# A fused attention and FFN kernel on one core: the end in two token halves, three reordered steps near the start, FFN weights scaled on GpSimd

## The chip, the cores and the metric

One core of a Trainium2 chip runs the whole program. The metric is the device time of one execution in microseconds (us). Three executions of the kernel before took 569.95, 570.26 and 571.47 us; the median is 570.26 us. The profile is of one further execution.

## The reference

The input x has 4 sequences of 512 tokens with 128 features. It is layer-normalised to xn, and then

```
out = x + attention(xn) + ffn(xn)
```

Attention has 16 query heads in 4 groups; the 4 heads of a group share one key and one value head, all of 64 features. Queries and keys are RMS-normalised per head and rotated (all positions but the first), scores are q.k, the softmax runs over 512 keys, and the 16 head outputs are multiplied by Wo (1024 to 128). The FFN is three blocks of two linear layers with a residual around each block. Each weight is a 4-bit integer, scaled as `(q / 7.5 - 1) * scale` with one scale per 16 inputs, plus a product of two thin LoRA matrices; between the layers stand a layer norm and an exact GELU. Everything is float32.

## The kernel before

The program is written engine by engine with explicit semaphores: five instruction streams (SP for DMA issues, GpSimd, ScalarE, TensorE, VectorE), each in a fixed order, waiting on each other's counters. Nothing is scheduled at run time.

The work is cut into 16 *groups* n = 4b + g (sequence b, key group g), and each group into 16 *slots* s. A slot belongs to one head (s // 4) and one block of 128 keys (s % 4). TensorE's `body` (L902 to L914) does in each slot, in this order:

- `score_tile` (L737): two matmuls of 512 columns give scores of 128 keys by 512 queries; a float32 value is split in a rounded high part and a low rest, both in the type fp32r, so that single-pass matmuls keep the accuracy. ScalarE then takes the exponential.
- `max_tile` (L699): one matmul of a *later* group, 128 queries by 512 keys, of which VectorE's `reduce_max` (L972) takes the row maximum. The maxima must be known before the group's scores, since they are subtracted inside the score matmul as a 65th row of `q_hi`. Two PSUM banks alternate, so the matmul of tile i waits until the maximum of tile i - 2 is taken. In group 1 the slots 5, 6 and 7 do two tiles each (`MAX_TWICE_1`), to catch up.
- `pv_tile` (L758): four plain float32 matmuls (two passes each, so eight records) of probabilities with values, for the head whose exponentials are done; a column of ones in the values gives the softmax sum. VectorE's `normalise` (L978) divides.
- then small jobs in a shared pair of PSUM banks, `scratch_ps` (L863 to L900): projections (`proj`), transposes of rotated heads (`turn`), of normalised outputs (`out_turn`) and of the maxima (`maxrow`), the output projection (`out`), the FFN matmuls, and the transpose of the summed result to token rows (`final`). The uses alternate strictly between the two banks in the order of the tables `SCRATCH` (L45) and, for group 0, `GROUP_0` (L56); a use waits until its bank's previous use has been read (`begin`, L673).

A `turn` is read twice: ScalarE rounds the high parts (`round_hi`, L518), then VectorE subtracts them to get the low parts (`split`, L958), and only VectorE's last read frees the bank. A `maxrow` is read by ScalarE alone (`copy_max`, L532), and SP then issues a DMA that places it in `q_hi` (`place_max`, L357).

GpSimd does the rotation of group m in `rotate` (L446): five wide tensor operations and one power; it waits for `ss_ready`, the sums of squares that VectorE makes in `sum_squares` (L953). Between rotations it does the small powers of the layer norms.

In group 0, VectorE follows an order written out by hand (L1075 to L1123). It takes the maxima of group 0 there, scales the dequantised FFN weights in two halves of 128x384 (`scale_weights`, L1079) between them, and does the sums for rotation 2 after the last maximum (L1102).

The attention output of four head groups is summed feature-major in `y_t` together with the FFN result; `final` transposes it to token rows and adds it to `out_tok`, which holds x. For sequences 0 to 2 this happens in group 0 of the next sequence. For the last one it happens behind the loop, where four scratch uses `epi[0]` to `epi[3]` follow each other (L919 to L929 on TensorE, L667 on ScalarE, L1198 to L1203 on VectorE, L409 on SP): the transpose of the head pair 0 of the last group, the four PV tiles of the last head, three matmuls of 512 columns for pair 0, the transpose of pair 1, its rounding on ScalarE and the rest on VectorE, three more matmuls, the sum into `y_t`, the transpose of `y_t`, the sum with x, one DMA of 256 KB.

## Time and profile before

| | |
|---|---|
| median of three executions | 570.26 us |
| profiled execution | 570.16 us, of it the span from first to last instruction 568.4 us |
| mean granted TensorE clock | 0.994 |
| TensorE matmul busy | 545.3 us, 96% of the span, 3690 instructions |
| VectorE / ScalarE / GpSimd busy | 385.2 (68%) / 323.1 (57%) / 282.6 us (50%) |
| chain of work that ended last | TensorE 91%, VectorE 6%, ScalarE 1%, DMA 1% |

The page of the profile gives the busy time of each engine and, as a chain, the work that ended last, followed back through what released each step. Matmuls are pipelined: the record of one reaches beyond the start of the next, so the pace is read from start to start, and not from durations. The timeline view lists instructions in order of time, joined where like ones follow each other (x4), with the idle time of the engine in brackets and what ended it. Line numbers (L717) are those of the kernel before.

### The profile page before, as it was taken

The numbers are of one execution on the slowest core, as the hardware profiler recorded it, in microseconds if no ns is written. First come the engines' busy times: TensorE is split into PE (matmuls) and PEld (weight loads), VectorE is DVE, ScalarE is ACT, GpSimd is POOL, SyncE is SP. The second block draws the span as 40 slices with busy tenths as digits, with TensorE's granted clock in tenths as the row PEclk, the third lists the DMA queues.
The fourth block names the chain that finished last, engine by engine and source line by source line (L and its number), as shares of the span: only waits on it lengthen the run. The fifth ranks groups of instructions, "written<-read, shape, count | busy, mean of one in ns | idle before, by whom it ended". The sixth has DMA issues, their size and how long they took to land.

```text
span 568.4 us, 9719 instructions
## 1 busy us (share of the span) xinstructions
PE 545.3 (96%) x3690; PEld 488.1 (86%) x3690; DVE 385.2 (68%) x778; ACT 323.1 (57%) x623; POOL 282.6 (50%) x171
## 2 busy tenths in 40 slices
PE   3899899999999999999999999999999999999995
PEld 2557789898999989899899989999899988989894
DVE  6996787677766777776667677666566777675322
ACT  4657466566575646657554755756455664636341
POOL 4697936739175472927457390845638192000000
PEclk9989999999999999999999999999999999999998
DMA  8021220000001000100001010110001000010000
GB/s 206 21 58 33 58 42 2 20 18 20 20 8 32 19 20 20 38 20 1 19 20 38 20 20 19 24 29 6 20 19 39 20 20 20 6 33 1 20 1 18
DMA packets 11150, 15.25 MB, mean 27 GB/s; under 512 B 1408, under 2 KB 8352, under 8 KB 11104
## 3 DMA queue, kind: packets, MB, share of 16 engines
q1 hardware_dynamic: 11104, 14.63, 11.3%
q8 instruction: 30, 0.49, 0.4%
q14 instruction: 16, 0.13, 0.1%
HBM read 5.05 MB, written 1.05 MB: 11 GB/s over the span
## 4 chain that ended last, share of the span: by engine, by line
PE 91%; DVE 6%; ACT 1%; issue 1%; DMA 1%; POOL 0%; DVEq 0%; POOLq 0%
PE pv_ps L768 37%; PE score_ps L754 10%; PE score_ps L755 10%; PE max_ps L709 10%; PE scratch_ps L682 8%; PE scratch_ps L885 2%; PE scratch_ps L688 2%; PE scratch_ps L896 2%; PE scratch_ps L690 2%; PE scratch_ps L789 2%; PE scratch_ps L689 2%; PE scratch_ps L791 1%; PE scratch_ps L790 1%; PE max_ps L717 1%; DVE neg_max L975 1%
## 5 line engine op out<-in xcount | busy, mean ns | idle before, releaser
L768 PEld LDWEIGHTS pv_ps<-v_one,probs 128*128 128x128 f32 x2048 | 267.6, 191 | 22.3 <-issue 1.3
L768 PE MATMUL pv_ps<-v_one,probs 128*128 128x65 f32 x2048 | 256.2, 268 | 0.0
L975 DVE TENSOR_REDUCE neg_max<-max_ps 128x1 f32<-128x512 f32 x256 | 173.1, 686 | 71.9 <-PE max_ps L709 66.3
L546 ACT ACTIVATE probs<-score_ps 128x512 f32<-128x512 f32 x256 | 152.3, 595 | 120.8 <-PE score_ps L755 117.0
L754 PE MATMUL score_ps<-q_split,k_hi 128*128 128x512 f32 x256 | 121.0, 472 | 0.0
L755 PE MATMUL score_ps<-q_hi,k_lo 65*128 65x512 f32 x256 | 101.2, 395 | 0.0
L709 PE MATMUL max_ps<-k_hi,q_split 128*128 128x512 f32 x237 | 93.8, 400 | 1.7 <-DVE neg_max L975 1.7
L453 POOL TENSOR_TENSOR rotated<-raw 128x1280 f32<-128x1280 f32 x12 | 27.9, 2322 | 109.0 <-ACT v_one L512 109.0
L968 DVE TENSOR_TENSOR q_split<-scratch_ps,q_hi 64x512 fp32r<-64x512 f32 x62 | 42.8, 690 | 19.5 <-ACT q_hi L526 18.9
L709 PEld LDWEIGHTS max_ps<-k_hi,q_split 128*128 128x128 f32 x237 | 44.7, 190 | 12.7 <-DVE neg_max L975 2.7
L461 POOL TENSOR_TENSOR rms_rs<-sum_eps,minus_half 128x20 f32<-128x20 f32 x15 | 53.1, 3543 | 1.2
L754 PEld LDWEIGHTS score_ps<-q_split,k_hi 128*128 128x128 f32 x256 | 48.8, 191 | 4.7 <-issue 3.8
L515 ACT ACTIVATE raw<-scratch_ps 128x320 f32<-128x320 f32 x64 | 28.0, 437 | 43.3 <-PE scratch_ps L690 43.3
L755 PEld LDWEIGHTS score_ps<-q_hi,k_lo 65*128 65x128 f32 x256 | 49.0, 191 | 3.7 <-issue 2.9
L455 POOL TENSOR_TENSOR crossed<-raw,sin_w 128x640 f32<-128x640 f32 x30 | 46.5, 1572 | 1.5 <-DVE rotated L1056 1.5
L526 ACT ACTIVATE q_hi<-scratch_ps 64x512 fp32r<-64x512 f32 x60 | 35.6, 593 | 15.6 <-PE scratch_ps L682 13.3
L459 POOL TENSOR_TENSOR rotated<-raw,cos_w 128x1280 f32<-128x1280 f32 x15 | 43.8, 2917 | 0.0
L462 POOL TENSOR_TENSOR rotated<-rotated,crossed 128x1280 f32<-128x1280 f32 x15 | 43.7, 2913 | 0.0
L471 POOL TENSOR_TENSOR f_var<-f_mv,ln_eps 128x4 f32<-128x4 f32 x12 | 2.4, 203 | 77.7 <-DVE f_mv L1143 77.7
L465 POOL TENSOR_TENSOR rotated<-rotated,rms_rs 128x1280 f32<-128x1280 f32 x15 | 35.0, 2333 | 1.2
L1000 DVE TENSOR_TENSOR o_lo<-scratch_ps,o_hi 128x512 fp32r<-128x512 f32 x32 | 22.0, 688 | 19.7 <-ACT o_hi L530 19.7
L682 PE MATMUL scratch_ps<-ident,rotated 128*128 128x128 f32 x188 | 28.4, 274 | 2.9 <-DVE q_split L968 1.3
(117 smaller groups left out, 652.5 us busy)
## 6 DMA issues: line engine op xcount, KB each, us to landing
q_split<-q_hi SPq DMA_DIRECT2D x32, 256.0 KB, 3.0
out_tok<-x SPq DMA_DIRECT2D x5, 256.0 KB, 3.4
out<-out_tok SPq DMA_DIRECT2D x4, 256.0 KB, 3.5
xn_t<-w_proj SPq DMA_DIRECT2D x1, 576.0 KB, 7.4
h<-x SPq DMA_DIRECT2D x2, 256.0 KB, 4.2
o_tok<-wo SPq DMA_DIRECT2D x1, 512.0 KB, 3.3
q_hi<-max_row SPq DMA_DIRECT2D x31, 4.0 KB
o_tok<-qweights SPq DMA_DIRECT2D x1, 384.0 KB, 5.7
```

The costliest lines, as they stand in the source:

```text
L455: nc.gpsimd.tensor_tensor(halves(crossed[:])[:, :, :, s, :], halves(r[:])[:, :, :, 1 - s, :], halves(sin_w[:])[:, :, :, s, :], ALU.mult).t ...
L459: nc.gpsimd.tensor_tensor(dst[:], r[:], cos_w[:], ALU.mult).then_inc(pool_step, 1)
L461: nc.gpsimd.tensor_tensor(rms_rs[:], sum_eps[:], minus_half[:], ALU.pow).then_inc(pool_step, 1)
L462: nc.gpsimd.tensor_tensor(dst[:], dst[:], crossed[:], ALU.add).then_inc(pool_step, 1)
L546: nc.scalar.activation(probs[s // NT % 2][:, s % NT, :], score_ps[s % 2][:], ACT.Exp).then_inc(exp_done, 1)
L682: last = nc.tensor.transpose(ps[:, c * P:(c + 1) * P], tiles(c), ident[:])
L709: nc.tensor.matmul(max_ps[s % 2][:], q_split[slot][:, s // NT, (s % NT) * P:(s % NT + 1) * P], k_hi[slot][:], start=True, stop=True).then_ ...
L754: nc.tensor.matmul(score_ps[s % 2][:], k_hi[g][:, keys], q_split[g][:, hd, :], start=True, stop=False)
L755: nc.tensor.matmul(score_ps[s % 2][:], k_lo[g][0:65, keys], q_hi[g][0:65, hd, :], start=False, stop=True).then_inc(score_full, 1)
L768: last = nc.tensor.matmul(pv_ps[hd % 2][:, c * 65:(c + 1) * 65], probs[hd % 2][:, kc, c * P:(c + 1) * P], v_one[slot][:, kc, :], start=(kc ...
L968: last = nc.vector.tensor_tensor(q_split[slot][64:128, head, :], ps[64 * k:64 * k + 64, :], q_hi[slot][0:64, head, :].bitcast(F32), ALU.su ...
L975: nc.vector.tensor_reduce(neg_max[slot][:, s:s + 1], max_ps[s % 2][:], AX.X, ALU.max, negate=True).then_inc(max_done, 1)
```

## The change

1. **End in two token halves.** The transpose of the summed `y_t` and its addition to `out_tok` become a scratch use `final` in slot 15 of the last group. Behind the loop the last head's PV is done in two halves of 256 tokens, in two banks (`pv_ps[1]`, `score_ps[0]`). Each half is normalised, transposed, rounded and multiplied by Wo on its own, now with the tokens as the stationary operand, so that the result comes out in token rows: 24 matmuls of 128 columns in place of 6 of 512 and a transpose. Each half is added to `out_tok` and stored by its own DMA of 128 KB.
2. **Group 1's second maxima behind PV.** Where a slot has two max tiles, TensorE does the second one after the slot's PV tile.
3. **FFN weights scaled on GpSimd**, in one operation of 128x768 between rotation 1 (with the layer norm of x[1]) and rotation 2, in place of VectorE's two halves.
4. **Sums for rotation 2 sooner**: VectorE does `sum_squares(2, 0)` after the maxima of tiles 8 to 11 of group 0, ahead of 12 to 15.
5. **Row of maxima ahead of slot 14's turn**: in group 0's slot 14, the use `maxrow` comes before `turn` (2, 1), on TensorE and ScalarE, and so the two change banks.

```diff
@@ -56,7 +56,7 @@
            5: [("proj", 3, 2)], 6: [("maxrow", 0, 1), ("turn", 1, 0)], 7: [("proj", 3, 3), ("turn", 1, 1)],
            8: [("turn", 1, 2)], 9: [("xn_turn", 1)], 10: [("lora", 0)], 11: [("lora", 1)], 13: [("turn", 2, 0)],
-           14: [("turn", 2, 1), ("maxrow", 1, 0)], 15: [("turn", 2, 2)]}
+           14: [("maxrow", 1, 0), ("turn", 2, 1)], 15: [("turn", 2, 2)]}
 GROUP_0_MAX = {0: [(0, 6), (0, 7)], 2: [(0, 8), (0, 9)], 3: [(0, 10), (0, 11)], 4: [(0, 12), (0, 13)],
@@ -81,6 +81,8 @@
         elif b > 0 and g == 0:
             uses.append(("final", b - 1))
+        elif (b, g) == (B - 1, GROUPS - 1):
+            uses.append(("final", b))
     last = b == B - 1
...
@@ -406,9 +413,12 @@
 
             batches(body)
-            read(sp, epi[3])
-            sp.dma_start(out[B - 1].rearrange("(t p) d -> p t d", p=P), out_tok[:]).then_inc(out_stored, 16)
-            sp.wait_ge(out_stored, 16 * B)
+            for part in range(2):
+                sp.wait_ge(end_rows_ready, part + 1)
+                tiles = slice(2 * part, 2 * part + 2)
+                sp.dma_start(out[B - 1].rearrange("(t p) d -> p t d", p=P)[:, tiles, :],
+                             out_tok[:, tiles, :]).then_inc(out_stored, 16)
+            sp.wait_ge(out_stored, 16 * (B + 1))
 
@@ -489,6 +499,8 @@
             rotate(1, last_two(1), 1, squares_done=True)
             next_xn(1)
+            pool.wait_ge(deq, 1)
+            nc.gpsimd.tensor_tensor(deq_w, deq_w, scale_rep, ALU.mult).then_inc(deq, 1)
             rotate(2, last_two(2), 0, squares_done=True)
@@ -660,12 +672,14 @@
                 elif s == 9:
                     square(3, [early["proj", 3, t] for t in (NT - 2, NT - 1)], 1)
-            act.wait_ge(deq, 3)
+            act.wait_ge(deq, 2)
             read(act, early["lora", 1])
             copy_h0(0)
             batches(body)
-            for pair in range(2):
-                round_o(epi[pair], pair)
+            round_o(epi[0], 0)
+            for part in range(2):
+                nc.scalar.activation(o_hi[:, 1, 2 * P * part:2 * P * (part + 1)], full(act, epi[1 + part])[:, 0:2 * P],
+                                     ACT.Copy).then_inc(o_hi_ready, 1)
 
@@ -896,20 +910,23 @@
                                      stop=True).then_inc(scratch_full[u.bank], 1)
                 elif what == "final":
-                    read(pe, scratch_at(b, 0, "out"))
+                    read(pe, scratch_at(b, g, "out"))
                     turn4(u, lambda t: y_t[:, t * P:(t + 1) * P])
 
             def body(b, g):
                 n = b * GROUPS + g
                 for s in range(SLOTS):
                     score_tile(n, g, s)
-                    for m, tile in max_tiles(b, g, s):
+                    tiles = max_tiles(b, g, s)
+                    for m, tile in tiles[0:1]:
                         max_tile(m, tile)
                     hd = s // NT - 1
                     if hd >= 0:
                         pv_tile(n * HG + hd, g, hd, s % NT)
                     else:
                         pv_tile(n * HG - 1, (g + 3) % GROUPS, HG - 1, s % NT)
+                    for m, tile in tiles[1:]:
+                        max_tile(m, tile)
                     for what, arg, u in uses_at(b, g, s):
@@ -917,16 +934,45 @@
 
             out_turn(epi[0], B * H - 2, 1, 0)
-            for c in range(NT):
-                pv_tile(B * H - 1, 3, HG - 1, c)
-            read(pe, epi[0])
-            ps = begin(epi[2])
-            out_matmuls(ps, H // 2 - 2, 0)
-            out_turn(epi[1], B * H, 1, 1)
-            read(pe, epi[1])
-            out_matmuls(ps, H // 2 - 1, 1).then_inc(scratch_full[epi[2].bank], 1)
-            read(pe, epi[2])
-            turn4(epi[3], lambda t: y_t[:, t * P:(t + 1) * P])
+            end_pv = (pv_ps[1], score_ps[0])
+            pe.wait_ge(exp_done, B * H * NT)
+            pe.wait_ge(o_ready, B * H - 2)
+            for part in range(2):
+                for c in range(2):
+                    rows = slice((2 * part + c) * P, (2 * part + c + 1) * P)
+                    for kc in range(NT):
+                        last = nc.tensor.matmul(end_pv[part][:, c * 65:(c + 1) * 65], probs[1][:, kc, rows],
+                                                v_one[GROUPS - 1][:, kc, :], start=(kc == 0), stop=(kc == NT - 1))
+                last.then_inc(end_pv_full, 1)
+
+            def end_turn(part):
+                pe.wait_ge(end_o_ready, part + 1)
+                if part == 0:
+                    pe.wait_ge(o_ready, B * H - 1)
+                ps = begin(epi[1 + part])
+                for c in range(2):
+                    last = nc.tensor.transpose(ps[:, c * P:(c + 1) * P], o_tok[1][:, 2 * part + c, P:2 * P], ident[:])
+                last.then_inc(scratch_full[epi[1 + part].bank], 1)
+
+            def end_out(pair, part):
+                read(pe, epi[0] if pair == 0 else epi[1 + part])
+                pe.wait_ge(max_done, B * H * NT)
+                chunk = H // 2 - 2 + pair
+                for c in range(2):
+                    rows = slice((2 * part + c) * P, (2 * part + c + 1) * P)
+                    ps = max_ps[part][:, c * D:(c + 1) * D]
+                    nc.tensor.matmul(ps, o_hi[:, pair, rows], w_o_hi[:, chunk, :], start=(pair == 0 and c == 0), stop=False)
+                    nc.tensor.matmul(ps, o_hi[:, pair, rows], w_o_lo[:, chunk, :], start=False, stop=False)
+                    last = nc.tensor.matmul(ps, o_lo[:, pair, rows], w_o_hi[:, chunk, :], start=False,
+                                            stop=(pair == 1 and c == 1))
+                return last
+
+            end_turn(0)
+            end_out(0, 0)
+            end_turn(1)
+            end_out(0, 1)
+            for part in range(2):
+                end_out(1, part).then_inc(end_out_full, 1)
 
@@ -1076,12 +1122,6 @@
             split(early["turn", 0, 1], 0, 0, 1)
             split(early["turn", 0, 0], 0, 0, 0)
-            def scale_weights(part):
-
-                cells = slice(part * FB * D, (part + 1) * FB * D)
-                dve.wait_ge(deq, 1)
-                nc.vector.tensor_tensor(deq_w[:, cells], deq_w[:, cells], scale_rep[:, cells], ALU.mult).then_inc(deq, 1)
-
             reduce_max(0, 4)
@@ -1093,13 +1133,11 @@
                                                q_hi[0][0:64, 2 + k, :].bitcast(F32), ALU.subtract)
             last.then_inc(early_turn_read, 1)
-            scale_weights(0)
             for s in range(8, 12):
                 reduce_max(0, s)
-            scale_weights(1)
+            sum_squares(2, 0)
             for s in range(12, 16):
                 reduce_max(0, s)
-            sum_squares(2, 0)
 
@@ -1113,7 +1151,7 @@
                     sum_squares(3, 1)
                 elif s == 11:
-                    dve.wait_ge(deq, 3)
+                    dve.wait_ge(deq, 2)
                     full(dve, early["lora", 1])
@@ -1147,7 +1185,7 @@
                         in1=h[f], op0=ALU.add, op1=ALU.add).then_inc(scratch_free[u.bank], 1)
                 elif what == "final":
-                    final_rows(u, b)
+                    final_rows(u, b if g == 0 else B)
                 elif what == "out" and g == 0:
@@ -1197,10 +1235,25 @@
             normalise(B * H - 2, HG - 2, 1)
             split_o(epi[0], 2 * B * GROUPS - 1, 0)
-            normalise(B * H - 1, HG - 1, 1)
-            split_o(epi[1], 2 * B * GROUPS, 1)
-            add_out(epi[2])
-            final_rows(epi[3], B)
+            for part, ps in enumerate((pv_ps[1], score_ps[0])):
+                tiles = slice(2 * part, 2 * part + 2)
+                dve.wait_ge(end_pv_full, part + 1)
+                pv = ps[:, 0:2 * 65].rearrange("p (c d) -> p c d", d=65)
+                nc.vector.reciprocal(inv_sum[1][:, tiles], pv[:, :, DH]).then_inc(end_inv_ready, 1)
+                dve.wait_ge(end_inv_ready, part + 1)
+                nc.vector.tensor_tensor(o_tok[1][:, tiles, 3 * DH:4 * DH], pv[:, :, 0:DH],
+                                        inv_sum[1][:, tiles].unsqueeze(2).to_broadcast([P, 2, DH]),
+                                        ALU.mult).then_inc(end_o_ready, 1)
+            for part in range(2):
+                cells = slice(2 * P * part, 2 * P * (part + 1))
+                ps = full(dve, epi[1 + part])
+                dve.wait_ge(o_hi_ready, 2 * B * GROUPS + part)
+                nc.vector.tensor_tensor(o_lo[:, 1, cells], ps[:, 0:2 * P], o_hi[:, 1, cells].bitcast(F32),
+                                        ALU.subtract).then_inc(scratch_free[epi[1 + part].bank], 1)
+            for part in range(2):
+                rows = out_tok[:, 2 * part:2 * part + 2, :].rearrange("p t d -> p (t d)")
+                dve.wait_ge(end_out_full, part + 1)
+                nc.vector.tensor_tensor(rows, max_ps[part][:, 0:2 * D], rows, ALU.add).then_inc(end_rows_ready, 1)
 
 
 def kernel(**inputs):
```

## Rows read from the trace of the kernel before

**Rows 1.** Waits of TensorE, 95 to 548 us: total us, times, longest.

```profile
PE max_ps L709 <- DVE neg_max L975: 0.4, 1, 0.4
```

**Rows 2.** Busy us per stretch and engine; granted clock, DMA share, GB/s last.

```profile
35.00:95.00 60.00, 55.26 (x355) 45.99 (x354) 47.34 (x89) 37.51 (x77) 41.06 (x28) 1.00 0.17 41
548.00:568.40 20.40, 14.56 (x104) 12.51 (x102) 6.34 (x13) 4.26 (x8) 0.00 (x0) 0.92 0.05 14
...
566.00:568.40 2.40, 0.00 (x0) 0.00 (x0) 0.00 (x0) 0.00 (x0) 0.00 (x0) 0.50 0.38 109
```

**Rows 3.** Timeline of TensorE, group 0, slots 2 to 4: start, us, instruction.

```profile
36.35 0.73 PE L717 MATMUL max_ps<-k_hi,q_hi 64*128 64x512 f32 x2
37.01 0.50 PE L754 MATMUL score_ps<-q_split,k_hi 128*128 128x512 f32 x1
...
37.93 0.34 PE L690 MATMUL scratch_ps<-w_hi,xn_lo 128*128 128x384 f32 x1
39.45 1.06 PE L717 MATMUL max_ps<-k_hi,q_hi 64*128 64x512 f32 x2 [1.18 <-DVE neg_max L975]
40.44 0.50 PE L754 MATMUL score_ps<-q_split,k_hi 128*128 128x512 f32 x1
```

**Rows 4.** Timeline of VectorE, the same stretch and the sums for rotation 2.

```profile
36.56 2.02 DVE L1083 TENSOR_TENSOR o_tok<-o_tok,h 128x384 f32<-128x384 f32 x1
38.61 2.63 DVE L975 TENSOR_REDUCE neg_max<-max_ps 128x1 f32<-128x512 f32 x4
...
46.11 1.48 DVE L955 TENSOR_REDUCE ss<-rotated 128x20 f32<-128x1280 f32 x1
```

**Rows 5.** Timeline of GpSimd, from rotation 1's end to rotation 3's.

```profile
40.10 0.20 POOL L483 TENSOR_TENSOR ln_shift<-zeros,ln_shift 128x4 f32<-128x4 f32 x1
...
47.67 0.23 POOL L458 TENSOR_TENSOR sum_eps<-ss,rms_eps 128x20 f32<-128x20 f32 x1 [4.06 <-DVE ss L955]
47.85 2.92 POOL L459 TENSOR_TENSOR rotated<-raw,cos_w 128x1280 f32<-128x1280 f32 x1
...
72.36 2.33 POOL L465 TENSOR_TENSOR rotated<-rotated,rms_rs 128x1280 f32<-128x1280 f32 x1
```

**Rows 6.** Timeline of TensorE, slots 14 and 15 of group 0.

```profile
65.90 0.60 PE L682 MATMUL scratch_ps<-ident,rotated 128*128 128x128 f32 x4
66.84 0.27 PE L734 MATMUL scratch_ps<-ident,neg_max 128*8 128x128 f32 x1 [0.34 <-DVE k_lo L963]
...
68.55 0.40 PE L755 MATMUL score_ps<-q_hi,k_lo 65*128 65x512 f32 x1
70.25 0.63 PE L682 MATMUL scratch_ps<-ident,rotated 128*128 128x128 f32 x4 [1.30 <-DVE q_split L968]
...
71.99 0.48 PE L754 MATMUL score_ps<-q_split,k_hi 128*128 128x512 f32 x1
```

**Rows 7.** Timeline of TensorE, the two max tiles of group 1's slot 5.

```profile
82.70 0.40 PE L709 MATMUL max_ps<-k_hi,q_split 128*128 128x512 f32 x1
84.34 0.50 PE L709 MATMUL max_ps<-k_hi,q_split 128*128 128x512 f32 x1 [1.25 <-DVE neg_max L975]
```

**Rows 8.** Timeline of all engines behind the loop.

```profile
555.86 3.68 PE L768 MATMUL pv_ps<-v_one,probs 128*128 128x65 f32 x32
...
559.80 0.42 DVE L984 TENSOR_TENSOR o_tok<-pv_ps,inv_sum 128x256 f32<-128x256 f32 x1
...
560.28 0.66 PE L682 MATMUL scratch_ps<-ident,o_tok 128*128 128x128 f32 x4
560.98 0.60 ACT L530 ACTIVATE o_hi<-scratch_ps 128x512 fp32r<-128x512 f32 x1 [4.32 <-PE scratch_ps L682]
...
562.76 0.40 PE L790 MATMUL scratch_ps<-o_hi,w_o_lo 128*128 128x512 f32 x1
...
563.00 0.39 PE L791 MATMUL scratch_ps<-o_lo,w_o_hi 128*128 128x512 f32 x1
...
565.65 0.38 SPq L410 DMA_DIRECT2D out<-out_tok  x1
```

More of the change, by code:

```diff
@@ L246, in attention_ffn @@
         streams_joined = sem("streams_joined")
+        end_pv_full = sem("end_pv_full")
+        end_inv_ready = sem("end_inv_ready")
+        end_o_ready = sem("end_o_ready")
+        end_out_full = sem("end_out_full")
+        end_rows_ready = sem("end_rows_ready")
         f_stat = sem("f_stat")
@@ L284, in attention_ffn @@
                         plan.setdefault((b, g, s), []).append(use + (later[b, g, use],))
-        epi = [Use(len(EARLY) + len(later) + n) for n in range(4)]
+        epi = [Use(len(EARLY) + len(later) + n) for n in range(3)]
         def uses_at(b, g, s):
```

## The prediction

> **What bounds the kernel now.** First read the page: TensorE is busy for 96% of the span and makes up 91% of the chain that ended last, so a change pays only where TensorE stands still or has less to do. Next the waits of TensorE over the long middle: from 95 to 548 us it waited once, for 0.4 us [rows 1]. There is nothing to win there, and what is won ahead of it arrives undiminished at the end, since the other engines are fed by TensorE there. Then the stretches: from 35 to 95 us TensorE is busy for 55.3 of 60 us, and behind 548 us for 14.6 of 20.4 [rows 2]. Last the timelines of these two, where the brackets name three stalls in the first (1.18, 1.30 and 1.25 us [rows 3, 6, 7]) and a chain of single steps in the second [rows 8].
>
> **Slot 3 of group 0 (scaling on GpSimd).** The reader is to see that TensorE's last projection matmul starts at 37.93 and that the pair of max tiles behind it starts at 39.45 for want of VectorE [rows 3]. VectorE spent 36.56 to 38.58 on the first half of the FFN scaling and only then took maxima [rows 4]. Without it the maximum of tile 8 (its matmul was issued at 36.35, some 0.4 us long) is taken from about 36.8 to 37.5, before TensorE is done with the projection. Free of the stall, the pair would start at 37.93 + 0.17 = 38.10 (0.17 is the pace of a 384-column matmul there) and the next score at 38.10 + 0.66 = 38.76, 0.66 being the pair in slot 2 (36.35 to 37.01). It started at 40.44 [rows 3]. **Gain 1.7 us.**
>
> What is late next? The sums for rotation 2 (1.48 us [rows 4]) now stand ahead of the maxima of tiles 12 to 15: VectorE takes tiles 8 to 11 until 39.9, the sums until 41.3, tiles 12 and 13 until 42.7, and TensorE wants the last of these at 42.93: nothing, with 0.1 to 0.3 us to spare.
>
> The scaling itself is new on GpSimd and not in the trace. Nearest rows: 2.92 us for two operands of 128x1280 and 2.33 for one with a broadcast [rows 5], times 768/1280: 1.4 to 1.75 us; I take 1.75, the form with two full operands. It starts at 40.3 [rows 5]; the two crossed products behind it (3.4 us before the wait for the sums) end at 45.4, and rotation 2 goes on at 45.4 in place of 47.67, 2.2 us sooner, since the sums are ready by 41.3. Neither is on TensorE's path. But it keeps cover: rotation 3 ended at 74.69 [rows 5] and TensorE turned it at 77.7, so a TensorE that is 2.8 us earlier (below) would have had 0.2 us left; with rotation 3 at about 72.4 it has 2.4. **Cost 0.**
>
> **Slots 14 and 15 of group 0 (row of maxima first).** Now: turn (2, 1) at 65.90, then the row waits until VectorE has read turn (2, 0), 66.84, and in slot 15 turn (2, 2) waits for VectorE's read of turn (2, 1) until 70.25, though its score ended its issue at 68.55 + 0.23 = 68.78 [rows 6]. With banks exchanged the row goes through at 65.90, and turn (2, 1) waits for turn (2, 0) until 66.84. The four transposes (0.37 us) then stand behind the wait and not before it: slot 14 ends 0.36 us later. In slot 15, turn (2, 2) has the bank of the row, which ScalarE copies before its roundings, at about 67: no wait. **Gain 70.25 - 68.78 - 0.36 = 1.1 us.** Queued behind the later turn are VectorE's tiles 9 and 10 of group 1 (until 69.05), its subtraction (until 70.5) and tiles 11 and 12 (until 71.8). Group 1's first max tile, at about 71.4 where group 1's first score starts at 71.99 - 1.1 = 70.9, needs tile 11's maximum at 71.15: just in time. SP's placing DMA for the row goes out about 1 us sooner, so that score has as long for it as before.
>
> **Slot 5 of group 1 (second max behind PV).** The second max tile waits 1.25 us for VectorE [rows 7]. That maximum hangs on a chain from the turn in slot 3 through ScalarE and VectorE, so it moves with TensorE and the wait stays in being; but the PV tile (0.84 us: 32 records in 3.5 us are four of them [rows 8]) now fills it. Gain 0.8 us. In slots 6 and 7 the first tiles come up against maxima taken 0.1 us too late; I take 0.15 off. **Gain 0.65 us.** Together near the start: 1.67 + 1.1 + 0.65 = 3.4 us.
>
> **The end.** On the path from 555.42 on, in the times before. The transpose of the earlier sum comes first and costs TensorE 0.44, the pace of a turn there: the pair's transpose ends at 556.30. PV takes the 3.5 us of before [rows 8], its halves end at 558.05 and 559.80. Beside it VectorE adds the earlier rows, normalises head 62, subtracts pair 0 (until 558.2) and normalises the first half (until 558.75). From 559.80 TensorE does two transposes (0.22), six matmuls, two transposes, 18 matmuls. Matmuls of the single-pass type with 128 columns are not in the trace. Bounds: the pace of short matmuls with a fresh stationary operand is 3.5 us/32 = 0.11 us [rows 8]; that of the same type with 512 columns is 0.24 (562.76 to 563.00 [rows 8]). I take 0.11, since the load of the stationary operand is the same and the stream is near in length; both ends stay. So TensorE ends its issue at 559.80 + 0.44 + 24 x 0.11 = 562.88. ScalarE's rounding of a half (0.4, from 0.60 for 512 columns) and VectorE's halves (0.42 for 256 columns [rows 8]) lie beside the matmuls: the second half's low part is ready at 562.0, its six matmuls begin at 562.2. Last matmul done 563.03, VectorE's half-sum 0.42, second store issued at 563.5. It was issued at 565.65 [rows 8]: gain 2.15 us.
>
> The store: its tail, 565.65 to 568.4, is 2.75 us, of which the DMA engines moved data for 0.38 x 2.40 = 0.9 us [rows 2]. Half the bytes take half of that away if the first store is out of the way (issued 0.65 earlier, 0.45 of data): between 0 and 0.45; I take 0.45. **Gain 2.6 us.**
>
> The Trainium skill has two rules here that would move this. "TensorE: Matmul & The Clock Gate", section Back-to-back issue gap, gives about 81 ns per matmul of 128 columns in a stream of loads and matmuls: 24 x 0.03 = 0.7 us sooner, 563.5 in all; the rows at 0.11 disagree. "DMA: Bandwidth & Descriptors", section Anatomy of one DMA, gives some 2.0 us fixed plus bytes / 436 GB/s: halving saves 0.3 and not 0.45; no row here has a store of half the size.
>
> **Sum.** 3.4 + 2.6 = 6.0 us, from 570.16 (the profiled execution): 564.2. The median of the runs is 0.1 higher: **564.3 us**. Its own range, by 0 to 0.45 of the store, 0.3 us per hop behind PV and 0.5 in the early stalls: 563.3 to 565.4.
>
> **Rivals.**
> *Short matmuls are no shorter.* If 128 columns of the single-pass type cost the 0.24 of 512, all 24 stand on the path behind PV: 24 x 0.13 = 3.1 us more, the end loses 0.5 and the whole gains 2.9: 567.4. For it: a transpose of 128 columns has a record of 0.27 us as against 0.40 for 512 columns, so much of a record does not depend on the length. Against: PV's pace.
> *VectorE becomes the bound in group 1.* It is busy for 47.3 of the 60 us [rows 2], and between 71 and 84 us nearly without a break. If TensorE comes sooner and only waits longer for maxima there, the gains of slots 15 and 5 are given back, 1.75 us: 566.0. Against: its brackets in that stretch name ScalarE behind TensorE's turns, so the chain moves along.
> *Slower: short matmuls with nothing overlapped.* Six of them accumulate in the same 128 columns. If each waited for the one before to drain and then for its own load (0.27 + 0.19 = 0.46 us), behind PV 24 x 0.35 = 8.4 us would be added: 572.7. From 0.36 us per matmul (0.11 + 6.0/24) the change is a loss. Against: PV accumulates eight records in the same columns at 0.11.
> *It does not do what it says:* rotation 2 gets its sums sooner, but scaling stands ahead of it on GpSimd; I have both at nothing already, so this costs no time.
>
> **Chances.** Forecast 0.56, no shorter matmuls 0.20, VectorE the bound 0.18, slower 0.06. The range that holds 8 in 10 takes in the first three but for their tails: 563.2 to 567.9. A measurement of this kernel can tell about 0.3% (1.7 us) from no change: faster is below 568.5. The first and third cases lie there fully, the second for the most part, and all with something unforeseen taken off: faster 0.86, same 0.08, slower 0.06.
>
> **What would show it.** TensorE's bracket ahead of L717's pair in slot 3 gone, and the first score of group 1 some 2.8 us earlier, near 69.2; no bracket ahead of slot 15's turn but one of about 0.9 ahead of slot 14's; in group 1's slot 5, PV ahead of a wait of 0.4 to 0.6; TensorE without waits from 92 to 545; behind the last PV a pace of 0.11 between the 24 matmuls and the second store about 3.7 us behind PV's end. Wrong if that pace is 0.2 or more, or if a wait of over 0.5 us on VectorE or GpSimd appears in groups 1 to 3.

## The result, and the profile after

The executions of the changed kernel took 563.40, 563.88, 565.58 and 573.97 us, median 564.73, beside a median of 570.87 for four of the kernel before on the same chip. The ratio is 0.9894, with a 95% interval of 0.9852 to 0.9936: between 0.6 and 1.5% faster. One of the four, 573.97 us at a mean granted clock of 0.975, is left out of the ratio; without it the median is 563.88. The profiled execution took 563.88 us, of it the span 562.1; the profiled one of before took 570.16 with a span of 568.4. That is **6.28 us less, where 6.0 was forecast**, and the median of the four came out 0.4 us above the predicted 564.3. Executions differ in the clock that TensorE was granted, and the times below are told with its mean where that matters: the two profiled ones stand at 0.994 (before) and 0.996 (after), and both had their low stretch near the start in the same place (0.82 from 27.5 to 30 us, 0.50 from 30 to 32.5; 1.00 is 2.4 GHz and 0.50 the lower level, 1.2).

The stretches of the page [rows 2] after the change (busy us per engine, granted clock, DMA share):

```profile
35.00:95.00 60.00, 58.35 (x381) 49.26 (x381) 47.28 (x90) 39.90 (x82) 45.53 (x32) 1.00 0.17 41
546.00:562.10 16.10, 13.37 (x108) 12.69 (x107) 6.19 (x16) 3.45 (x7) 0.00 (x0) 0.98 0.06 17
```

TensorE is now busy for 58.35 of the 60 us from 35 to 95, where it was busy for 55.26. Its waits from 32 to 95 us, in us, number and longest:

```profile
PE scratch_ps L696 <- DVE k_lo L1009: 1.2, 2, 0.7
PE max_ps L723 <- DVE neg_max L1021: 0.4, 1, 0.4
```

Before, the same stretch had five waits (1.3, 1.2, 1.2, 0.5 and 0.3 us); three are left, of which the one of 0.5, in slot 7, is an old one. Their places, in TensorE's timeline, beside [rows 3, 6, 7] (and the scores of group 1's slots 5 and 8, 79.14 and 87.23):

```profile
36.08 0.72 PE L731 MATMUL max_ps<-k_hi,q_hi 64*128 64x512 f32 x2
...
37.91 0.72 PE L731 MATMUL max_ps<-k_hi,q_hi 64*128 64x512 f32 x2
38.56 0.50 PE L768 MATMUL score_ps<-q_split,k_hi 128*128 128x512 f32 x1
...
63.44 0.48 PE L768 MATMUL score_ps<-q_split,k_hi 128*128 128x512 f32 x1
...
64.94 0.63 PE L696 MATMUL scratch_ps<-ident,rotated 128*128 128x128 f32 x4 [0.67 <-DVE k_lo L1009]
...
67.22 0.60 PE L696 MATMUL scratch_ps<-ident,rotated 128*128 128x128 f32 x4
...
68.92 0.48 PE L768 MATMUL score_ps<-q_split,k_hi 128*128 128x512 f32 x1
...
79.14 0.39 PE L768 MATMUL score_ps<-q_split,k_hi 128*128 128x512 f32 x1
...
79.84 1.00 PE L782 MATMUL pv_ps<-v_one,probs 128*128 128x65 f32 x8
81.26 0.50 PE L723 MATMUL max_ps<-k_hi,q_split 128*128 128x512 f32 x1 [0.42 <-DVE neg_max L1021]
...
87.23 0.39 PE L768 MATMUL score_ps<-q_split,k_hi 128*128 128x512 f32 x1
```

Three more lines of the kernel before, for the same intervals: the scores of group 0's slot 14 and of group 1's slots 5 and 8.

```profile
65.34 0.48 PE L754 MATMUL score_ps<-q_split,k_hi 128*128 128x512 f32 x1
...
82.23 0.39 PE L754 MATMUL score_ps<-q_split,k_hi 128*128 128x512 f32 x1
...
90.89 0.39 PE L754 MATMUL score_ps<-q_split,k_hi 128*128 128x512 f32 x1
```

The pair of slot 3 (37.91) follows its projection without a bracket. In slot 14 the turn waits 0.67 us, in slot 15 it does not wait, and in group 1's slot 5 PV stands ahead of a wait of 0.42 us.

GpSimd, in the place of [rows 5]:

```profile
39.63 1.82 POOL L503 TENSOR_TENSOR o_tok<-o_tok,h 128x768 f32<-128x768 f32 x1
...
44.43 0.22 POOL L468 TENSOR_TENSOR sum_eps<-ss,rms_eps 128x20 f32<-128x20 f32 x1
...
69.11 2.33 POOL L475 TENSOR_TENSOR rotated<-rotated,rms_rs 128x1280 f32<-128x1280 f32 x1
```

And the end, beside [rows 8], in the timeline of all engines:

```profile
554.38 1.95 PE L944 MATMUL score_ps<-v_one,probs 128*128 128x65 f32 x16
...
556.16 0.39 PE L954 MATMUL scratch_ps<-ident,o_tok 128*128 128x128 f32 x2
...
556.31 0.31 PE L964 MATMUL max_ps<-w_o_hi,o_hi 128*128 128x128 f32 x1
...
558.99 0.28 PE L965 MATMUL max_ps<-w_o_lo,o_hi 128*128 128x128 f32 x1
...
559.10 0.27 PE L966 MATMUL max_ps<-w_o_hi,o_lo 128*128 128x128 f32 x1
559.19 1.05 SPq L419 DMA_DIRECT2D out<-out_tok  x2
559.41 0.42 DVE L1256 TENSOR_TENSOR out_tok<-max_ps,out_tok 128x256 f32<-128x256 f32 x1 [0.25 <-PE max_ps L966]
```

From the two transposes at 556.16 to the last of the 24 matmuls at 559.10 the matmuls start 0.11 us apart (558.99 to 559.10; 0.14 once behind each pair of transposes), and nothing waits between them.

### The profile page after: what moved, and what is told of

Read it like the earlier page. It is cut to its first block, busy times and chain, and to the rows that moved or that the text cites. A ratio compares the mean times of both kernels' runs of the same rounds, so it can differ in the third digit from the quotient of the medians.

```text
span 562.1 us, 9765 instructions
## 1 busy us (share of the span) xinstructions
PE 545.5 (97%) x3708; PEld 490.1 (87%) x3708; DVE 382.5 (68%) x780; ACT 323.5 (58%) x624; POOL 284.2 (51%) x172
## 3 DMA queue, kind: packets, MB, share of 16 engines
HBM read 5.05 MB, written 1.05 MB: 11 GB/s over the span
## 4 chain that ended last, share of the span: by engine, by line
PE 93%; DVE 3%; ACT 2%; issue 1%; DMA 0%; POOL 0%; DVEq 0%; POOLq 0%
PE pv_ps L782 37%; PE score_ps L768 11%; PE score_ps L769 10%; PE max_ps L723 10%; PE scratch_ps L696 8%; PE scratch_ps L702 2%; PE scratch_ps L899 2%; PE scratch_ps L910 2%; PE scratch_ps L704 2%; PE scratch_ps L703 2%; PE scratch_ps L803 1%; PE scratch_ps L804 1%; PE scratch_ps L805 1%; PE max_ps L731 1%; PE score_ps L811 1%
## 5 line engine op out<-in xcount | busy, mean ns | idle before, releaser
L782 PEld LDWEIGHTS pv_ps<-v_one,probs 128*128 128x128 f32 x2016 | 264.0, 191 | 22.2 <-issue 1.3
L782 PE MATMUL pv_ps<-v_one,probs 128*128 128x65 f32 x2016 | 252.5, 268 | 0.0
```

What stands on the lines that cost most here:

```text
L782: last = nc.tensor.matmul(pv_ps[hd % 2][:, c * 65:(c + 1) * 65], probs[hd % 2][:, kc, c * P:(c + 1) * P], v_one[slot][:, kc, :], start=(kc ...
```

## The experiments

Each kernel is the changed one with one edit, unless it says otherwise. An *interval* here is the time between the starts of two named instructions, which does not depend on how late TensorE came to the first. The ratios are to the kernel before on the same chip, with their 95% intervals; those of the single edits overlap, so what one edit is worth is read from intervals in the traces.

**Old end, new start** (edit 1 undone).

```diff
-            for part in range(2):
-                for c in range(2):
...
-            end_turn(0)
-            end_out(0, 0)
...
+            for c in range(NT):
+                pv_tile(B * H - 1, 3, HG - 1, c)
...
+            turn4(epi[3], lambda t: y_t[:, t * P:(t + 1) * P])
```

> The new start (edits 2 to 5) with the old end. Theory (the gains near the start reach the end undiminished, and the end is worth its own 2.6 us): the first score of group 1 stands 32.8 us behind the pair of max tiles of slot 2 as in the changed kernel, and not 35.6 as before; the chain behind the last PV tile is that of before, from slot 15's end (555.42 before) to the span's end 13.0 us; time some 3.4 us under before, about 566.9. Rival (the gains near the start are lost on the way and all of the 6 us came from the end): time within 1 us of before, with waits of TensorE between 95 and 545 us of some 3 us in sum.

Measured: 566.63 us median, ratio 0.9952 (0.9925 to 0.9979). The short waits near the start are those of the changed kernel (1.2 in two, 0.4). From slot 2's pair (35.58) to the first score of group 1 (68.46) it takes 32.88 us, from slot 15's end (551.30) to the span's end (564.3) 13.0. The theory held.

**New end, old start** (edits 2 to 5 undone).

```diff
-           14: [("maxrow", 1, 0), ("turn", 2, 1)], 15: [("turn", 2, 2)]}
+           14: [("turn", 2, 1), ("maxrow", 1, 0)], 15: [("turn", 2, 2)]}
...
-            nc.gpsimd.tensor_tensor(deq_w, deq_w, scale_rep, ALU.mult).then_inc(deq, 1)
...
-                    for m, tile in tiles[1:]:
-                        max_tile(m, tile)
...
+            scale_weights(0)
```

> The old start with the new end (edit 1 alone). Theory: slot 2's pair of max tiles to the first score of group 1 takes 35.6 us as before, the end behind slot 15 takes 10.3 us against 13.0; time some 2.6 us under before, about 567.7. Rival (gains near the start lost on the way): about 564.7, the time of the whole change. Rival (the end depends on TensorE being early): the new end gives nothing, 570.

Measured: 567.34 us median, ratio 0.9957 (0.9919 to 0.9996). The old stalls of 1.18, 1.3 and 1.2 us were back in its profile, and the end behind slot 15 took 571.0 - 560.65 = 10.35 us. The interval from slot 2's pair to the first score of group 1 cannot be read in it: the granted clock was 0.50 from 42.5 to 55 us, and it took 77.21 - 35.99 = 41.2 us (the profiled execution 572.77 us, at a mean clock of 0.985). The theory held for the end and the stalls; by the medians and within their intervals the two parts add up, and each alone is a part of the gain.

**Scaling back on VectorE** (edits 3 and 4 undone: the halves at their old places, the sums for rotation 2 behind the last maximum).

```diff
-            nc.gpsimd.tensor_tensor(deq_w, deq_w, scale_rep, ALU.mult).then_inc(deq, 1)
...
+            scale_weights(0)
             for s in range(8, 12):
                 reduce_max(0, s)
-            sum_squares(2, 0)
+            scale_weights(1)
             for s in range(12, 16):
                 reduce_max(0, s)
+            sum_squares(2, 0)
```

> The changed kernel with edits 3 and 4 undone: FFN weights scaled by VectorE in two halves, sums for rotation 2 after tile 15. Theory (the first half of the scaling stands ahead of the maxima that slot 3 waits for): TensorE's bracket ahead of slot 3's pair is back at 1.2 us, the pair of slot 2 to the first score of slot 4 takes 4.1 us against 2.5, everything behind it is 1.6 us later, 565.5 to 566.3. Rival (VectorE's time is not what slot 3 waits for): no bracket, same time as the changed kernel.

**Missed.** 565.75 us median, ratio 0.9924 (0.9889 to 0.9960), and no bracket in slot 3. That the median lies in the range expected is luck: at the same mean clock of 0.994 the changed kernel took 565.58. TensorE's timeline (slot 3's pair), VectorE's and GpSimd's of this kernel:

```profile
39.58 0.86 PE L729 MATMUL max_ps<-k_hi,q_hi 64*128 64x512 f32 x2
```

```profile
37.94 0.56 DVE L1127 TENSOR_TENSOR o_tok<-o_tok,h 128x384 f32<-128x384 f32 x1
```

```profile
35.73 2.33 POOL L475 TENSOR_TENSOR rotated<-rotated,rms_rs 128x1280 f32<-128x1280 f32 x1
38.02 0.54 POOL L437 TENSOR_TENSOR ln_var<-ln_mv,ln_eps 128x4 f32<-128x4 f32 x1
```

The half that took 2.02 us before [rows 4] took 0.56. It began when GpSimd's last wide multiplication of rotation 1 was nearly over; GpSimd's small operation behind it took 0.54 us, where it took 0.21 in the changed kernel. VectorE came later here because TensorE did: TensorE's granted clock was 0.59, 0.50 and 0.55 in the three stretches of 2.5 us from 27.5 to 35. In the kernel with the old start the same half began at 36.21, inside that multiplication (35.47 for 2.33 us), took 2.01 us, and the stall was there (VectorE, GpSimd, TensorE):

```profile
36.21 2.01 DVE L1125 TENSOR_TENSOR o_tok<-o_tok,h 128x384 f32<-128x384 f32 x1
```

```profile
35.47 2.33 POOL L475 TENSOR_TENSOR rotated<-rotated,rms_rs 128x1280 f32<-128x1280 f32 x1
```

```profile
39.09 1.06 PE L729 MATMUL max_ps<-k_hi,q_hi 64*128 64x512 f32 x2 [1.18 <-DVE neg_max L1017]
```

So the stall seemed to hang on where VectorE reaches the scaling. The kernel called "scaling back, sooner" below was made to tell.

**Sums for rotation 2 back behind the maxima** (edit 4 undone).

```diff
-            sum_squares(2, 0)
             for s in range(12, 16):
                 reduce_max(0, s)
+            sum_squares(2, 0)
```

> The changed kernel with edit 4 alone undone: the scaling stays on GpSimd, the sums for rotation 2 come after the maximum of tile 15. Theory (rotation 2 is not on TensorE's path): GpSimd waits some 1.3 us for the sums and its rotations 2 and 3 end 1.3 us later (rotation 3 at about 72.7, TensorE turns it at 74.6), no new wait of TensorE, same time as the changed kernel within 0.3 us in the trace. Rival (the sums sooner are what pays): a wait of TensorE ahead of a turn in slot 13 or in group 1's slot 2 of 0.5 us or more.

Measured: 564.73 us median, ratio 0.9920 (0.9889 to 0.9950). GpSimd waits 2.75 us for the sums, more than the 1.3 expected (the granted clock was 0.52, 0.50 and 0.61 in the three stretches from 27.5 to 35 us, so that VectorE came later), and rotation 3 ends at 74.12 (71.44 in the changed kernel), still ahead of its turn at 75.97; TensorE has no new wait. Edit 4 is worth nothing by itself.

**Row of maxima back behind the turn** (edit 5 undone).

```diff
-           14: [("maxrow", 1, 0), ("turn", 2, 1)], 15: [("turn", 2, 2)]}
+           14: [("turn", 2, 1), ("maxrow", 1, 0)], 15: [("turn", 2, 2)]}
```

> The changed kernel with edit 5 alone undone: in slot 14 of group 0 the turn comes before the row of maxima again. Theory (the exchange of the banks takes the wait on VectorE's subtraction off slot 15): TensorE's bracket of 1.3 us ahead of slot 15's turn is back, the one ahead of slot 14's turn (0.67) shrinks to one of 0.3 ahead of the row; the score of slot 14 to the first score of group 1 takes 6.6 us against 5.5, and everything behind it is 1.1 us later. Rival (the order does not matter, VectorE is the bound there): the same 5.5 us, or the 1.1 us given back as a shorter wait in group 1's slot 5.

Measured: 566.72 us median, ratio 0.9937 (0.9872 to 1.0003). From the score of slot 14 (62.72) to the first score of group 1 (69.35) it takes 6.63 us, in the changed kernel 68.92 - 63.44 = 5.48. The edit is worth 1.15 us there, as the theory had it:

```profile
62.72 0.48 PE L768 MATMUL score_ps<-q_split,k_hi 128*128 128x512 f32 x1
...
64.21 0.27 PE L748 MATMUL scratch_ps<-ident,neg_max 128*8 128x128 f32 x1 [0.34 <-DVE k_lo L1009]
...
67.61 0.63 PE L696 MATMUL scratch_ps<-ident,rotated 128*128 128x128 f32 x4 [1.30 <-DVE q_split L1014]
...
69.35 0.48 PE L768 MATMUL score_ps<-q_split,k_hi 128*128 128x512 f32 x1
```

**Second maxima back ahead of PV** (edit 2 undone).

```diff
-                    for m, tile in tiles[0:1]:
+                    for m, tile in tiles:
                         max_tile(m, tile)
...
-                    for m, tile in tiles[1:]:
-                        max_tile(m, tile)
```

> The changed kernel with edit 2 alone undone: both max tiles of group 1's slots 5 to 7 ahead of PV again. Theory: the bracket ahead of the second tile of slot 5 is 1.25 us again in place of 0.42; the score of slot 5 to the score of slot 8 takes 8.7 us against 8.1, everything behind it 0.6 us later. Rival (VectorE is the bound of these slots): 8.1 us as in the changed kernel.

Measured: 565.99 us median, ratio 0.9924 (0.9878 to 0.9969). The wait of 1.25 us is back, and score of slot 5 to score of slot 8 takes 89.41 - 80.75 = 8.66 us against 87.23 - 79.14 = 8.09: 0.57 us. The theory held.

```profile
80.75 0.39 PE L768 MATMUL score_ps<-q_split,k_hi 128*128 128x512 f32 x1
...
82.87 0.50 PE L723 MATMUL max_ps<-k_hi,q_split 128*128 128x512 f32 x1 [1.25 <-DVE neg_max L1019]
...
89.41 0.39 PE L768 MATMUL score_ps<-q_split,k_hi 128*128 128x512 f32 x1
```

**One store of 256 KB** (behind the second half-sum, the rest of the end as changed).

```diff
-            for part in range(2):
-                sp.wait_ge(end_rows_ready, part + 1)
...
+            sp.wait_ge(end_rows_ready, 2)
+            sp.dma_start(out[B - 1].rearrange("(t p) d -> p t d", p=P), out_tok[:]).then_inc(out_stored, 16)
```

> The changed kernel with one store of 256 KB behind both half-sums in place of two of 128 KB. Theory (half the bytes take half of the data time off the tail): from the last half-sum's end to the span's end 2.75 us in place of 2.27, nothing else moves, 0.5 us slower. Rival (the tail is a fixed time): the tail stays at 2.2 to 2.3 us. Rival (two issues cost more than they save): the tail gets shorter.

Measured: 564.29 us median, ratio 0.9895 (0.9851 to 0.9940). The second half-sum ended at 559.34 + 0.42 = 559.76 and the span at 562.5, 2.74 us later; in the changed kernel 562.1 - 559.83 = 2.27. Two stores are worth 0.47 us, and the median cannot show it.

```profile
559.34 0.42 DVE L1253 TENSOR_TENSOR out_tok<-max_ps,out_tok 128x256 f32<-128x256 f32 x1 [0.25 <-PE max_ps L963]
```

**24 matmuls of 64 columns.**

```diff
-                    ps = max_ps[part][:, c * D:(c + 1) * D]
-                    nc.tensor.matmul(ps, o_hi[:, pair, rows], w_o_hi[:, chunk, :], start=...
+                    ps = max_ps[part][:, c * D:c * D + 64]
+                    nc.tensor.matmul(ps, o_hi[:, pair, rows], w_o_hi[:, chunk, 0:64], start=...
```

> The changed kernel with the 24 matmuls of the end on 64 columns of Wo in place of 128; half of the last sequence's attention output of group 3 is left out. Theory (the pace of 0.11 us is that of loading a fresh stationary operand of 128 columns): the pace stays at 0.11 us, from the first of the 24 to the last 3.0 us as in the changed kernel. Rival (the pace is that of the moving columns, at twice the time per column that 512 columns show): the pace falls to 0.06 us and the 24 end 1.3 us sooner.

The first two and the last two of the 24 in TensorE's timeline:

```profile
563.48 0.28 PE L964 MATMUL max_ps<-w_o_hi,o_hi 128*128 128x64 f32 x1
563.59 0.28 PE L965 MATMUL max_ps<-w_o_lo,o_hi 128*128 128x64 f32 x1
...
566.12 0.28 PE L965 MATMUL max_ps<-w_o_lo,o_hi 128*128 128x64 f32 x1
566.24 0.28 PE L966 MATMUL max_ps<-w_o_hi,o_lo 128*128 128x64 f32 x1
```

0.11 us apart, as with 128 columns. Half the columns save nothing, so the columns do not set the pace. That the load of the stationary operand sets it is what is left of the theory; a fixed time per matmul would look the same, and no run here tells the two apart. (One execution, 571.02 us at a mean granted clock of 0.981; the clock was 1.00 during the 24.)

**Three more moves of the same kind:** group 0's slot 7 does `turn` (1, 1) behind PV, slot 14 `turn` (2, 1) behind its max tiles, group 1's slot 5 the second max tile behind the scratch work.

```diff
+                if s == 14:
+                    use_0(("turn", 2, 1))
                 if s >= NT:
                     pv_tile(s // NT - 1, 0, s // NT - 1, s % NT)
+                if s == 7:
+                    use_0(("turn", 1, 1))
...
                     for what, arg, u in uses_at(b, g, s):
                         scratch_work(b, g, what, arg, u)
+                    if s == 5:
+                        for m, tile in tiles[1:]:
+                            max_tile(m, tile)
```

> The changed kernel with its three remaining waits of TensorE filled in the same way: in group 0's slot 7 turn (1, 1) stands behind PV, in slot 14 turn (2, 1) behind the max tiles, and in group 1's slot 5 the second max tile behind the projection and the row of maxima. Theory (each wait hangs on a chain of ScalarE and VectorE that moves with TensorE, so work put ahead of it fills it): score to score, slot 7 takes 2.5 us in place of 3.04, slot 14 2.7 in place of 3.23, group 1's slot 5 2.6 in place of 3.00; 1.4 us sooner from there on, 562.5 where the changed kernel has 563.9. Rival (VectorE has no time left between 66 and 80 us): the gains come back as a wait for maxima in group 1's slots 0 to 7, less than 0.5 us is left.

**Mostly missed**: 565.10 us median, ratio 0.9899 (0.9868 to 0.9931). Each slot became shorter (slot 7 2.29 us instead of 3.04, slot 14 2.77 instead of 3.23, slot 5 2.47 instead of 3.00), but two new waits came up one and two slots later:

```profile
54.35 0.46 PE L731 MATMUL max_ps<-k_hi,q_hi 64*128 64x512 f32 x1 [0.59 <-DVE neg_max L1032]
...
84.25 0.50 PE L723 MATMUL max_ps<-k_hi,q_split 128*128 128x512 f32 x1 [0.64 <-DVE neg_max L1032]
```

From the score of slot 7 to that of group 1's slot 8 it takes 40.95 us instead of 41.28: of 1.7 us, 0.33 is left. The rival was right in what it forecast, if partly at another place and for another reason. In front of the first wait VectorE itself had stood idle for ScalarE:

```profile
51.54 1.39 DVE L1025 TENSOR_TENSOR q_split<-scratch_ps,q_hi 64x512 fp32r<-64x512 f32 x2 [2.26 <-ACT q_hi L538]
```

From the turn of slot 7 to the next maxima that VectorE takes it is 53.52 - 49.58 = 3.94 us, in the changed kernel 51.68 - 47.71 = 3.97; at the second wait 83.52 - 77.95 = 5.57 against 82.14 - 76.59 = 5.55. So this chain from the turn through ScalarE and VectorE is the bound there, and not VectorE's load: what is won ahead of these maxima is waited for behind them.

**Scaling back on VectorE, late** (both halves behind the last maximum of group 0, the sums sooner).

```diff
-            nc.gpsimd.tensor_tensor(deq_w, deq_w, scale_rep, ALU.mult).then_inc(deq, 1)
...
             for s in range(12, 16):
                 reduce_max(0, s)
+            scale_weights(0)
+            scale_weights(1)
```

> The changed kernel with the scaling on VectorE again, but in both halves behind the maximum of tile 15, at about 44.3 us, where VectorE stands idle for 2.6 us. In the runs so far a half took 2.02 us where it began inside an operation of GpSimd on two SBUF operands and 0.56 where GpSimd had just finished. Theory (an operation of VectorE with both inputs in SBUF and one of GpSimd exclude each other for a whole instruction): the first half stands until GpSimd's multiplication of rotation 2 ends, the second until its power (3.5 us) ends, so VectorE is late for k_lo in slot 7 and TensorE's wait there grows from 0.5 to 2 us or more. Rival (VectorE's place in the order is all that mattered): 0.5 us for each half, 1.1 in all, no new wait, the time of the changed kernel.

Missed in one point: the second half ran (46.24 to 46.82) while GpSimd's power of rotation 2 did, without being held up by it; the first began just ahead of the power.

```profile
45.78 1.05 DVE L1127 TENSOR_TENSOR o_tok<-o_tok,h 128x384 f32<-128x384 f32 x2
```

```profile
45.96 3.77 POOL L471 TENSOR_TENSOR rms_rs<-sum_eps,minus_half 128x20 f32<-128x20 f32 x1
```

565.51 us median, ratio 0.9909 (0.9856 to 0.9961), and TensorE's waits are those of the changed kernel. This trace has a low clock up to 35 us, like that of the kernel with the scaling back, where the old place cost nothing either. The execution at a mean clock of 0.996, that of the changed kernel's profile, took 564.15 us, the changed kernel's 563.88. So GpSimd was probably not needed, and it was enough to take the scaling out of its place; no trace of this kernel at the profile's clock shows it.

**Scaling back, sooner** (edits 3 and 4 undone, and two instead of six filler matmuls behind the first max tiles, so that VectorE may reach the scaling sooner).

```diff
             first_max_tile(5)
-            keep_busy(6, score_ps[1][:])
+            keep_busy(2, score_ps[1][:])
...
+            scale_weights(0)
             for s in range(8, 12):
                 reduce_max(0, s)
-            sum_squares(2, 0)
+            scale_weights(1)
...
```

> The kernel with edits 3 and 4 undone (scaling on VectorE at its old place), with 2 in place of 6 filling matmuls of 512 columns ahead of group 0's first score, so that TensorE and VectorE come to the scaling earlier against GpSimd, whose order does not depend on them there. Theory (exclusion): where the scaling begins inside GpSimd's last multiplication of rotation 1 (35.7 to 38.1 us), it ends 0.4 to 0.5 us behind its end, and slot 3's pair of max tiles starts at about 39.2 whenever TensorE got there; a bracket of 0.5 to 2 us. Where it begins before that, it takes 0.6 and there is no bracket. Rival (the half itself takes 2 us of VectorE): 2.0 us and a bracket of 1.2 wherever it begins.

```profile
38.59 0.72 PE L729 MATMUL max_ps<-k_hi,q_hi 64*128 64x512 f32 x2
```

```profile
35.55 0.56 DVE L1127 TENSOR_TENSOR o_tok<-o_tok,h 128x384 f32<-128x384 f32 x1
...
40.32 1.71 DVE L1127 TENSOR_TENSOR o_tok<-o_tok,h 128x384 f32<-128x384 f32 x1
```

```profile
35.65 2.65 POOL L475 TENSOR_TENSOR rotated<-rotated,rms_rs 128x1280 f32<-128x1280 f32 x1
```

The first half came ahead of GpSimd's multiplication, as the theory had it: 0.56 us, no bracket in slot 3 (its pair is at 38.59), and it was GpSimd that took longer (2.65 instead of 2.33). The second half began inside a crossed product of GpSimd's and took 1.71. 566.49 us median, ratio 0.9937 (0.9901 to 0.9973).

**Slot 14's move alone** (of the three).

The diff is the first two added lines of that of the three moves, with `turn` (2, 1) left out of the slot's other uses.

> The changed kernel with one move of the last experiment kept: in group 0's slot 14, the turn (2, 1) behind the slot's max tiles and ahead of its PV. Slot 7 and group 1's slot 5 stay as in the changed kernel. Theory: in slot 14 the wait for the bank (0.67 us) is filled by the max tiles; score of slot 14 to score of slot 15 takes 2.77 us as in the kernel with three moves, against 3.23, and nothing in group 1 takes it back, since group 1's first maxima then come from a VectorE that has 0.4 us of room: 0.45 us sooner from slot 15 on, about 563.4 us where the changed kernel has 563.9, and no new wait of TensorE over 0.3 us between 60 and 95 us. Rival: VectorE reaches the low part of the later turn after another maximum, so that slot 15's turn or group 1's slots 0 to 5 wait for it, and slot-14 score to slot-8 score of group 1 is as long as in the changed kernel (23.8 us): 563.9.

Measured: 563.11 us median, ratio 0.9914 (0.9860 to 0.9967), the profiled execution 563.77. The wait shrinks to 0.20 and slot 14 takes 66.37 - 63.60 = 2.77 us, as the theory had it (63.60 is the score of slot 14, 66.37 that of slot 15); the first slot of group 1 takes 0.16 more, and score of slot 14 to score of group 1's slot 8 is 87.12 - 63.60 = 23.52 us against 23.79. So 0.27 of 0.45 us stays, between theory and rival. Executions at the full clock took 562.9 to 563.1 us, the changed kernel's 563.4, and the kernel with three moves 562.90 and 563.02: no slower than any version here, by less than the interval can show.

## Why the prediction was right

**Slot 3: 1.67 forecast, 1.61 measured, for a reason the prediction had by half.** Slot-2 pair to slot-4 score took 40.44 - 36.35 = 4.09 us before and takes 38.56 - 36.08 = 2.48. The scaling did hold up the maxima. But the prediction took its 2.02 us as the price of the operation, and four traces show that it is not: begun at 36.56 [rows 4] or 36.21 it took 2.0 us and TensorE stood still for 1.18; begun at 35.55 or 37.94 it took 0.56 and nothing waited. The long ones began inside GpSimd's multiplication of 2.33 us and ended 0.42 us behind it (38.58 behind 38.16, 38.22 behind 37.80). The second halves, begun inside the first of GpSimd's crossed products (1.55 us), took 0.82, 1.05, 1.07 and 1.71 us in four traces, and each ended 0.41 to 0.43 us behind that product. So the time of the operation is the rest of GpSimd's and some 0.4 us. GpSimd's time there hardly moves between kernels (35.4 to 35.9), while VectorE's hangs on TensorE, that is on the granted clock between 27.5 and 35 us. So the term holds for executions in which VectorE arrives inside that multiplication, as at the profile's clock of 0.82 and 0.50 in two stretches, and not for those in which it arrives before or behind. The kernel with the scaling back in its place bears it out: at a mean clock of 1.000 it took 563.35 and 563.41 us, the changed kernel 563.40. There the whole change should be worth 1.17 + 0.57 + 2.64 = 4.4 us; the fastest executions of before, 567.6 us at 0.997, are 4.2 above that. In the two traces with the full clock up to there (old end, old row), which have no scaling on VectorE, VectorE was done with what stood ahead of it at 35.75 and 35.53, and GpSimd's multiplication began at 35.88 and 35.65: VectorE would have been first by 0.1 us. And with all four edits near the start undone, executions at 0.999 took 565.08 to 565.27 us, 1.7 to 1.9 above the changed kernel's 563.40, that is 1.17 + 0.57 and next to nothing for slot 3. That slot 3 had no stall in these executions was not seen: none of them has a trace. So it was in part luck that the sum of 6.0 was met: the two profiled executions had the same low stretch, and in the one of before VectorE came to the scaling inside GpSimd's multiplication.

"SBUF — State Buffer", section Who interferes with whom, in the Trainium skill, states that a VectorE instruction with two inputs in SBUF contends with a GpSimd instruction that reads SBUF, and calls the ports that they share an exclusive lock. The wide operations here agree (2.0 or 1.71 us against 0.56, and GpSimd 0.32 longer when VectorE was first); the power on 128x20 does not show a lock for all of its 3.77 us, since the second of the late halves ran inside it in 0.58 us.

**Slots 14 and 15: 1.1 forecast, 1.17 measured** (71.99 - 65.34 = 6.65 before, 5.48 after), and 1.15 with the edit undone. The wait ahead of slot 14's turn is 0.67 and not 0.9.

**Group 1's slot 5: 0.65 forecast, 0.57 measured** (90.89 - 82.23 = 8.66 before, 8.09 after), and 0.57 again with the edit undone. VectorE's part as the bound (the rival at 566.0) did not come, but what it forecast was near: one step further, in the kernel with three more moves, 1.4 of 1.7 us came back as waits for its maxima. Executions at the full clock bear out both terms: 564.31 and 564.45 us with edit 5 undone, 563.90 and 563.95 with edit 2 undone, beside 563.40.

**The sum near the start**: first score of group 1 at 68.92, forecast 69.2. PV's end moved from 555.42 (slot 15's, before) to 551.76, by 3.66 us, of which 0.27 had come with an earlier start of the matmuls and 3.39 with the change (3.4 forecast). Between 95 and 545 us TensorE waited once, for 0.4 us, as before [rows 1].

**GpSimd**: scaling 1.82 us (1.75 forecast), rotation 2 resumed at 44.43 (45.4 forecast: the scaling began at 39.63 and not at 40.3, and the crossed products took 3.05 us and not 3.36, since no half of VectorE's stood against them), rotation 3 ended at 71.44, 3.2 us ahead of its turn at 74.61. Cost 0, as forecast; sums sooner worth 0, too.

**The end: 2.6 forecast, 2.64 measured** (555.42 to 568.4 was 12.98, 551.76 to 562.1 is 10.34). The second store was issued 3.7 us behind PV's end (559.9 and 556.16), as forecast. The pace was 0.11 us, the lower of its bounds, and the rivals with 0.24 and 0.36 are out. Column count does not set it. "TensorE: Matmul & The Clock Gate", section Back-to-back issue gap, in the Trainium skill, gives about 81 ns per matmul of 128 columns; the measured 0.11 us decides. The store's half was worth 0.47 (0.45 forecast), with a landing of 1.8 us for 128 KB against 2.3 for 256 KB. "DMA: Bandwidth & Descriptors", section Anatomy of one DMA, in the Trainium skill, gives 2.0 us plus bytes / 436 GB/s for DMAs that GpSimd issues; by that the half would save an estimated 0.3, but these stores are issued by SP, and the measured 0.47 decides.

## What to carry to other kernels

A stall read from one trace may be an accident of two engines meeting: before a gain is put at its full length, look at what the other engine does during the slow instruction, and ask whether both always come there at the same time. Waits that are filled by moving independent work ahead of them pay what the interval shows, until a chain through the other engines sets the time (here from a turn through ScalarE to VectorE's next maxima); one move too many comes back as a wait one or two slots later. Short matmuls with the result in token rows cost 0.11 us each here, with 128 columns as with 64, so this tail could be cut into halves at little cost.

## What was not expected of the hardware

- The same VectorE multiplication of 128x384 took anything from 0.56 to 2.02 us, by how far a wide GpSimd operation still had to go at its start. With TensorE's clock the start of the first half shifts by 1.7 us (36.21 to 37.94) between two kernels whose code is the same up to there.
- The granted clock from 27.5 to 35 us, in three stretches of 2.5, was 0.82, 0.50, 1.00 in the changed kernel, 1.00 in all three in the ones with the old end and with the old row, and 0.59, 0.50, 0.55 in the one with the scaling back, though TensorE's code up to there is the same. One profile shows one of these.
- A matmul of the single-pass type with 64 or 128 columns and a fresh stationary operand: 0.11 us either way.
